# A mixture-of-experts phase with one scatter per pair of experts and a tile for every pair

## The diff under test

Every pair of experts gets a tile of its own for tokens and results, and one gather and one scatter move the 112 partitions of a pair at once (the 16 partitions between the two experts get a row index out of bounds for the scatter). Because one scatter now holds rows of two experts, rows that go to the same token are summed on chip: a 112x112 matrix that tells which rows have the same target is made at the start for each pair, and a matrix product with it sums the weighed results; the second copy of such a token gets an index out of bounds. The weights are held for six pairs instead of four, and the input weights have a semaphore apart from the output weights. The loads of the weights take consecutive rows of the matrix to one partition, so a piece in memory is 7424 bytes long instead of 3712, and 3072 instead of 768; the transposes take every second or every fourth column to match. The loops are unrolled.

```diff
-    SLOTS = 8
-    PAIR_SLOTS = SLOTS // 2
-    GROUPS = EXPERTS // SLOTS
+    PAIRS = EXPERTS // 2
+    HELD = 6
+    EARLY = 4
...
-        x = [sb(f"x{n}", [BOTH, C + EXPERTS]) for n in range(PAIR_SLOTS)]
+        x = sb("x", [BOTH, PAIRS, C + EXPERTS])
...
+        y_sum = sb("y_sum", [BOTH, PAIRS, C])
...
-                    in_at = d["w_gate_up"][expert, :, :].rearrange("e (c p) f -> (e p) c f", p=CHUNK)
-                    out_at = d["w_out"][expert, :, :].rearrange("e (k p) c -> (e p) k c", p=INNER_CHUNK)
...
+        def load_in(engine, m):
+            if m >= HELD:
+                engine.wait_ge(in_made, m - HELD + 1)
+            for e in range(2):
+                engine.dma_start(w_in[2 * (m % HELD) + e][:, :, :],
+                                 d["w_gate_up"][2 * m + e].rearrange("(p c) f -> p c f", c=CHUNKS)).then_inc(w_in_loaded[m % HELD], 16)
+
+        def load_out(engine, m):
+            if m >= HELD:
+                engine.wait_ge(out_made, m - HELD + 1)
+            for e in range(2):
+                engine.dma_start(w_out[2 * (m % HELD) + e][:, :, :],
+                                 d["w_out"][2 * m + e].rearrange("(p k) c -> p k c", k=INNER_CHUNKS)).then_inc(w_out_loaded[m % HELD], 16)
...
-                    if expert >= SLOTS:
-
-                        pool.wait_ge(y_ready.sem, y_ready.after(0, expert - SLOTS))
...
+                def gather(m):
+                    nc.gpsimd.indirect_dma_start(out=x[:, m, :], out_offset=None, in_=z_gates.rearrange("b t c -> (b t) c"),
+                                                 in_offset=bass.IndirectOffsetOnAxis(ap=row_at[:, m, 0:1], axis=0)).then_inc(gathered[m], 16)
+
+                def scatter(m):
+                    pool.wait_ge(y_sum_ready, m + 1)
+
+                    if m:
+                        pool.wait_ge(scattered, 16 * m)
+                    nc.gpsimd.indirect_dma_start(out=result.rearrange("b t c -> (b t) c"), out_offset=bass.IndirectOffsetOnAxis(ap=row_at[:, m, 1:2], axis=0),
+                                                 in_=y_sum[:, m, :], in_offset=None, bounds_check=TOKENS - 1, oob_is_err=False,
+                                                 compute_op=ALU.add).then_inc(scattered, 16)
...
+                for m in range(2 * EARLY):
+                    gather(m)
+                pool.wait_ge(targets_made, 4)
+                for m in range(PAIRS):
+                    if m < PAIRS - 2 * EARLY:
+                        gather(m + 2 * EARLY)
+                    scatter(m)
...
+                def add_same(m):
+                    pe.wait_ge(y_ready, 2 * m + 2)
+                    nc.tensor.matmul(ps_y[:, m % 2, C:2 * C], same[:, m, :], y[:, m % 2, :], start=True, stop=True).then_inc(y_summed, 1)
...
+                for m in range(PAIRS):
+                    if m + 1 < PAIRS:
+                        turn(m + 1)
+                    go_in(m)
+                    if m > 0:
+                        turn_inter(m - 1)
+                    if m > 1:
+                        go_out(m - 2)
+                    if m > 2:
+                        add_same(m - 3)
...
+                for g in range(PAIRS // EARLY):
+                    dve.wait_ge(spread_made, g + 1)
+                    nc.vector.tensor_tensor(same[:, g * EARLY:(g + 1) * EARLY, :], ps_in[:, g // 2, g % 2, 0:EARLY * BOTH].rearrange("p (m s) -> p m s", s=BOTH),
+                                            spread(target, g), ALU.is_equal).then_inc(same_ready, 1)
...
+                def take_sum(m):
+                    dve.wait_ge(y_summed, m + 1)
+                    nc.vector.tensor_copy(y_sum[:, m, :], ps_y[:, m % 2, C:2 * C]).then_inc(y_sum_ready, 1)
```

More of the change, by code:

```diff
@@ L2131, in experts_phase @@
         sem = phase_semaphores(nc, ctx, "pf")
-        def per_pair(label, items=1):
-            return Progress(sem(label), [1] * (items * PAIR_SLOTS))
         ident = sb("ident", [P, P])
[L2137 to L2142, removed]
-        x = [sb(f"x{n}", [BOTH, C + EXPERTS]) for n in range(PAIR_SLOTS)]
+        ones = sb("ones", [BOTH, BOTH])
+        sums = sb("sums", [BOTH, 3, EXPERTS])
+        row = sb("row", [BOTH, PAIRS])
+        lifted = sb("lifted", [BOTH, PAIRS])
+        target = sb("target", [BOTH, PAIRS])
+        twice = sb("twice", [BOTH, PAIRS])
+        same = sb("same", [BOTH, PAIRS, BOTH])
+        row_at = sb("row_at", [BOTH, PAIRS, 2], I32)
+        w_in = [sb(f"w_in{n}", [CHUNK, CHUNKS, 2 * INNER]) for n in range(2 * HELD)]
+        w_out = [sb(f"w_out{n}", [INNER_CHUNK, INNER_CHUNKS, C]) for n in range(2 * HELD)]
+        x = sb("x", [BOTH, PAIRS, C + EXPERTS])
         x_t = [sb(f"x_t{n}", [CHUNK, CHUNKS, BOTH]) for n in range(2)]
@@ L2147, in experts_phase @@
         inter_t = sb("inter_t", [INNER_CHUNK, 2, INNER_CHUNKS * BOTH])
-        y = [sb(f"y{n}", [BOTH, C]) for n in range(PAIR_SLOTS)]
+        y = sb("y", [BOTH, 2, C])
+        y_sum = sb("y_sum", [BOTH, PAIRS, C])
         ps_x = ps("ps_x", [CHUNK, BANK])
@@ new lines, in experts_phase @@
+        targets_made = sem("targets_made")
+        w_in_loaded = [sem(f"w_in_loaded{n}") for n in range(HELD)]
+        w_out_loaded = [sem(f"w_out_loaded{n}") for n in range(HELD)]
+        gathered = [sem(f"gathered{m}") for m in range(PAIRS)]
+        scattered = sem("scattered")
+        x_turned, x_t_ready = sem("x_turned"), sem("x_t_ready")
+        in_made = sem("in_made")
+        silu_ready, inter_ready = sem("silu_ready"), sem("inter_ready")
+        inter_turned, inter_t_ready = sem("inter_turned"), sem("inter_t_ready")
@@ L2174, in rows_of @@
+        out_made, y_ready = sem("out_made"), sem("y_ready")
+        y_summed, y_sum_ready = sem("y_summed"), sem("y_sum_ready")
         def rows_of(e, wide=False):
             return slice(SIDE_AT * e, SIDE_AT if wide and e == 0 else SIDE_AT * e + CAPACITY)
[L2177 to L2182, removed]
+        def load_in(engine, m):
[4 more added lines that the diff above has]
+                                 d["w_gate_up"][2 * m + e].rearrange("(p c) f -> p c f", c=CHUNKS)).then_inc(w_in_loaded[m % HELD], 16)
@@ L2186, in _ @@
             def _(sp):
-                sp.dma_start(sums[:, :, :], slots.rearrange("k (c e) -> c k e", e=EXPERTS)).then_inc(sums_loaded, 16)
+                sp.wait_ge(sums_cleared, 1)
+                for e in range(2):
+                    sp.dma_start(sums[rows_of(e), :, :], slots.rearrange("k (c e) -> c k e", e=EXPERTS)).then_inc(sums_loaded, 16)
                 sp.dma_start(ident[:, :], d["ident"]).then_inc(ident_loaded, 16)
-                def load_weights(g, k, first):
-                    expert = bass.ds(g * SLOTS + k, 1)
-                    in_at = d["w_gate_up"][expert, :, :].rearrange("e (c p) f -> (e p) c f", p=CHUNK)
-                    out_at = d["w_out"][expert, :, :].rearrange("e (k p) c -> (e p) k c", p=INNER_CHUNK)
[L2194 to L2206, removed]
+                for m in range(PAIRS):
+                    load_in(sp, m)
+                    load_out(sp, m)
             @block.gpsimd
             def _(pool):
-                def gather(expert):
-                    n, at = expert // 2 % PAIR_SLOTS, rows_of(expert % 2)
-                    if expert >= SLOTS:
-                        pool.wait_ge(y_ready.sem, y_ready.after(0, expert - SLOTS))
-                    nc.gpsimd.indirect_dma_start(out=x[n][at, :], out_offset=None, in_=z_gates.rearrange("b t c -> (b t) c"),
-                                                 in_offset=bass.IndirectOffsetOnAxis(ap=row_at[:, expert, 0:1], axis=0)).then_inc(gathered[n], 16)
@@ L2218, in scatter @@
[L2218 to L2225, removed]
-                                                 compute_op=ALU.add).then_inc(scattered, 16)
@@ L2228, in _ @@
[L2228 to L2239, removed]
@@ L2259, in go_in, with turn @@
[L2259 to L2264, removed]
+                def turn(m):
+                    pe.wait_ge(gathered[m], 16)
+                    if m > 0:
+                        pe.wait_ge(x_t_ready, m)
+                    for c in range(CHUNKS):
+                        tr = nc.tensor.transpose(ps_x[:, c * BOTH:(c + 1) * BOTH], x[:, m, c:C:CHUNKS], ident[0:BOTH, 0:BOTH])
+                    tr.then_inc(x_turned, 1)
@@ L2265, in go_in @@
+                def go_in(m):
+                    pe.wait_ge(w_in_loaded[m % HELD], m // HELD * 32 + 32)
+                    pe.wait_ge(x_t_ready, m + 1)
+                    if m == 0:
+                        pe.wait_ge(same_ready, PAIRS // EARLY)
+                    if m > 1:
+                        pe.wait_ge(inter_ready, m - 1)
                     for part in range(2):
@@ L2268, in go_in, with turn_inter, go_out @@
                                 at = rows_of(e, True)
-                                mm = nc.tensor.matmul(ps_in[at, n % 2, part, 0:INNER], x_t[n % 2][:, c, at], w_in[2 * n + e][:, c, part * INNER:(part + 1) * INNER],
```

(141 more changed lines are left out.)

64 lines of the change are left out of this document (18 added, 46 removed).

## What the kernel has to compute

```python
xb = x[token_buf].reshape(E, CAP, H)              # E 32, CAP 48, H 192
gu = jnp.einsum('ech,ehf->ecf', xb, W_gate_up)    # per expert 192 x 928
g, u = jnp.split(gu, 2, axis=-1)
inter = jax.nn.silu(g) * u
yb = jnp.einsum('eci,eih->ech', inter, W_down)    # per expert 464 x 192
yb = yb * w_buf.reshape(E, CAP, 1)
routed = jnp.zeros((T, H), x.dtype).at[token_buf].add(yb.reshape(E * CAP, H))
```

## The kernel as it stood

| | |
|---|---|
| time, median of 3 runs | 4838.69 us (4829.95 to 4845.37) |
| profiled execution, its own time | 4847.43 us |
| its span | 4845.9 us |
| granted TensorE clock, mean | 0.931 |
| PE / DVE / ACT / POOL busy | 85% / 69% / 57% / 43% |
| experts phase in the span | from 4551.8 us to the end |
| first multiplication by weights in that phase | 4571.9 us |
| highest DMA rate in one of the page's 40 slices | 247 GB/s |

### Its profile

The page is one execution under the profiler, slowest core; times in us unless marked ns, Lnnn a source line. Parts: engine busy times, 40 slices in busy tenths (PEclk is TensorE's granted clock), DMA queues, the critical chain, the costliest instruction groups (busy, mean ns, idle before and its releaser), DMA issues. The chain is left out here.

```text
span 4845.9 us, 94133 instructions
## 1 busy us (share of the span) xinstructions
PE 4100.6 (85%) x27696; PEld 2614.8 (54%) x27696; DVE 3340.3 (69%) x6628; ACT 2755.2 (57%) x4213; POOL 2105.5 (43%) x1245
## 2 busy tenths in 40 slices
PE   7764999999999999848779899899987999999644
PEld 3322555555555555535534444444446888888421
DVE  8766999999999999936658888888873444344200
ACT  2222888888888888724457777777763333232100
POOL 6446999999999999944410000000001010000022
PEclk9876999999999999968889999999998999999876
DMA  4443222122222222138731111111114111110253
GB/s 139 159 155 105 69 76 62 51 81 69 76 72 73 72 77 68 35 81 247 229 111 47 43 43 43 44 43 43 43 37 103 41 34 37 34 47 15 81 142 90
DMA packets 436852, 377.44 MB, mean 78 GB/s; under 512 B 227731, under 2 KB 339117, under 8 KB 436778
## 3 DMA queue, kind: packets, MB, share of 16 engines
q1 hardware_dynamic: 430090, 360.14, 26.6%
q0 software_dynamic: 6688, 16.41, 1.3%
HBM read 234.56 MB, written 142.33 MB: 78 GB/s over the span
## 5 line engine op out<-in xcount | busy, mean ns | idle before, releaser
L335 DVE CUSTOM_DVE_ANT_0 first_negated<-first_ps_scores,first_masks 128x1024 f32<-128x1024 f32 x768 | 923.2, 1220 | 180.2 <-PE first_ps_scores L248 117.1
L387 ACT ACTIVATE first_probs<-first_negated,first_row_min 128x1024 f32<-128x1024 f32 x768 | 866.0, 1156 | 217.7 <-DVE first_row_min L335 202.3
L260 PE MATMUL first_ps_probs_t<-first_ident,first_probs 128*128 128x128 f32 x6144 | 836.5, 278 | 107.4 <-DVE first_probs_t L344 56.2
L260 PEld LDWEIGHTS first_ps_probs_t<-first_ident,first_probs 128*128 128x128 f32 x6144 | 713.3, 142 | 329.8 <-ACT first_probs L387 119.9
L898 POOL TENSOR_TENSOR lepe_total<-lepe_total,lepe_product 96x1024 f32<-96x1024 f32 x360 | 868.4, 2412 | 2.2
L888 POOL TENSOR_TENSOR lepe_product<-lepe_image,lepe_weights 96x1024 f32<-96x1024 f32 x360 | 698.6, 1942 | 25.9
L335 DVE CUSTOM_DVE_ANT_0 second_negated<-second_ps_scores,second_masks 128x128 f32<-128x128 f32 (+7 forms) x768 | 567.9, 753 | 192.6 <-PE second_ps_scores L248 169.2
L387 ACT ACTIVATE second_probs<-second_negated,second_row_min 128x128 f32<-128x128 f32 (+7 forms) x768 | 590.6, 779 | 120.6 <-DVE second_row_min L335 106.9
L260 PE MATMUL second_ps_probs_t<-second_ident,second_probs 128*128 128x128 f32 x3456 | 523.5, 279 | 63.2 <-ACT second_probs L387 62.8
L248 PE MATMUL first_ps_scores<-first_keys,first_queries 96*128 96x512 bf16 x1536 | 466.6, 385 | 73.1 <-DMA first_keys<-split_k 58.8
L396 ACT COPY first_probs_t<-first_ps_probs_t 128x512 f32<-128x512 f32 x768 | 414.2, 591 | 175.5 <-PE first_ps_probs_t L260 172.1
(11 more groups left out here) (205 smaller groups left out, 5720.2 us busy)
## 6 DMA issues: line engine op xcount, KB each, us to landing
first_masks<-mask SPq DMA_DIRECT2D x96, 512.0 KB, 7.4
pf_w_in<-w_gate_up SPq DMA_DIRECT2D x32, 696.0 KB
split_k<-pa_parts SPq DMA_DIRECT2D x96, 192.0 KB
first_queries<-split_q SPq DMA_DIRECT2D x96, 192.0 KB, 2.6
first_keys<-split_k SPq DMA_DIRECT2D x96, 192.0 KB, 2.7
split_k<-pc_parts SPq DMA_DIRECT2D x96, 192.0 KB, 3.0
second_queries<-split_q SPq DMA_DIRECT2D x96, 192.0 KB
second_keys<-split_k SPq DMA_DIRECT2D x96, 192.0 KB
```

The source lines that it names most:

```text
L260: tr = nc.tensor.transpose(ps_probs_t[:, h % RING, (b - first) * P:(b - first + 1) * P], probs[:, i % 2, b * P:(b + 1) * P], ident[:, :])
L335: nc.vector.tensor_tensor_reduce(negated[:, i % 2, 0:wide], ps_scores[:, i % 2, 0:wide], added, -1.0, 3.0e38, ALU.add, ALU.min, row_min[:, ...
L387: nc.scalar.activation(probs[:, i % 2, 0:wide], negated[:, i % 2, 0:wide], ACT.Exp, bias=row_min[:, i % items:i % items + 1], scale=-1.0). ...
```

## On the chip

The edit saved 1.1% of the run time.

| | before | after |
|---|---|---|
| time, median of 4 runs on one chip | 4835.6 us | 4784.69 us (4778.94 to 4787.59) |
| ratio, with 95% interval | | 0.989 (0.9877 to 0.9902) |
| span of the profiled execution | 4845.9 us | 4782.4 us |
| experts phase, from first record to end | 294.1 us | 236.3 us |
| first multiplication by input weights, after the phase's start | 20.1 us | 14.9 us |

The kernel is 50.9 us faster by the medians. In the two profiles the phase is 57.8 us shorter and the span 63.5 us; the profiled execution of the kernel before took 4847.4 us, 11.8 us more than its median. Part of this scatter lies ahead of the phase, where both kernels are the same: it started at 4551.8 us in one profile and at 4546.1 us in the other, and between 4535.8 and 4553.1 us in all profiles of this study.

What follows compares the result with a forecast made beforehand. The gather loop bounded the kernel before; without it, weights at 200 GB/s run from 4554 to 4725 us, remaining scatters add some 20 us, ending at 4745 us, 101 us earlier. Predicted time 4742 us, range 4708 to 4785.

Steps and rivals of the forecast that it cites:

- the loop through the gather: Experts phase: tile freed after weighing, gather lands 6.6 us later, then TensorE continues; bounds the 16.9 us per pair, removed by the change.
- TensorE's work: Experts phase, one of three remaining streams: 8.3 us of work per pair, about 8.8 us with the sum on chip.
- Scatters: Experts phase, one per pair, each waiting for the one before: 10 us under load, 5 us without; first at about 4598 us.
- Weights: Experts phase, 2.14 MB per pair: longer rows in memory give an estimated 200 GB/s, 10.7 us per pair, 171 us in all.
- unchanged rate of 162 GB/s: Weight stream in the experts phase staying at 162 GB/s, 13.2 us per pair: the end would be near 4780 us.
- Its sum: Experts phase: weights from 4554 to 4725 us, remaining scatters some 20 us, an end at 4745 us, 101 us earlier.

## Looking back

### Why the prediction was right in its direction and twice too large

Main cause of the measured gain: the loop through the gather is gone. In the kernel before, the token tiles of four pairs were reused, so a gather was issued only when a pair was weighed, landed 6.6 us later, and TensorE went on only then, 17.2 us per pair on average. Four tiles did not hide the gather because of TensorE's order: it transposes the tokens of pair m+4 before it multiplies pair m+3, and multiplies pair m by the output weights only after pair m+2 by the input weights. With nothing but a token tile for every pair (and unrolled loops) in the kernel before, the time fell from 4835.5 to 4808.2 us and the phase by 31.7 us. The kernel after has 26.1 us less in the phase than that one. By its parts, 6.6 us lie ahead of the first multiplication, which no longer waits for output weights. 7.8 us come from the fifteen steps, 13.0 instead of 13.5 us each, and 11.7 us from the end. There the chain has four scatters instead of five, but a part is the clock and not the change: TensorE's last work ran at a granted clock of 1.00 in the kernel after (4756 to 4770 us) and at 0.62 in the other (4777.5 to 4790.9 us), where the last multiplications by input weights took 6.43 instead of 3.33 us. These parts were read from the traces and not undone one by one, and the unrolled loops were not tried alone.

Point by point:

- That the loop through the gather bounds the kernel before, and that the change removes it: right. The kernel after waits for weights (68.7 us of TensorE's idle time) and hardly for gathers.
- TensorE's work, forecast at 8.8 us per pair: 8.3 us, and not the bound.
- Scatters, forecast at 10 us per pair under load: they were not in the way. The first went out 67 us after the phase's start, where the forecast had 46. They were mostly issued 13 to 15 us apart, as fast as results came, landed after 6.7 us (median), and only the last three waited for the one before; the last four started 3.4 to 4.1 us apart. The 112 rows cost GpSimd 1.5 us against 1.4 us for 48. The 10 us would have been too few at a higher rate: with the loads of output weights cut so that the weights ran at 231 GB/s, a scatter landed after 11.0 to 13.4 us and they went out 12.8 us apart, behind a step of 9.8 us.
- Weights, forecast at 200 GB/s and 10.7 us per pair because the pieces in memory get longer: this step failed. No run shows 200 GB/s from longer pieces; they came at 168 GB/s and 13.0 us per pair, and at 159 GB/s with the short pieces put back. Sixteen pairs at 2.3 us more are 37 us, the larger part of the 43 us between 4742 and 4784.7 us. What happened is close to the 4780 us that the prediction gave for an unchanged rate of 162 GB/s. (Its sum, an end 101 us earlier, makes 4738 us from the median of 4838.69 us; it stated 4742.)

Why the weights did not get faster: the output weights of an expert lie on 116 partitions, and such a load ran on 4 of the 16 DMA engines, in both kernels. In the trace the DMA share fell to 0.27 at 95 GB/s for a part of each cycle and was full at 269 GB/s in another; in the kernel before it stood at 0.26 and 99 GB/s from 4584 to 4586 us. The row of the table by stretches says so (the last three numbers are the granted TensorE clock, the DMA share and GB/s):

```profile
4584.00:4586.00 2.00, 0.57 (x2) 0.29 (x4) 0.00 (x0) 0.00 (x0) 0.00 (x0) 0.50 0.26 99
```

The four engines had to carry all output weights beside their part of the input weights: 232 pieces of 3072 bytes among four at 137 ns, 7.9 us, and 12 pieces of 7424 bytes each at 471 ns, 5.7 us, together 13.6 us against the step of 13.0. This is an estimate from mean times per piece: the same sum gave 21.6 us where the loads ran on two engines (116 pieces at 137 ns and 12 at 476 ns) and 19.9 were measured. Cutting the same load in 112 and 4 partitions gave a share of 1.04 at 231 GB/s, a step of 9.8 us and 4733.7 us; cutting it in two halves of 58 gave shares down to 0.12, two engines, a step of 19.9 us and 4882.8 us. So a load of output weights ran on four engines with 116 partitions, on two with 58, and on all 16 with 112. Why the number of partitions gives these numbers of engines was not shown.

The length of the pieces was worth less than forecast, but not nothing: with the old order of rows put back in the kernel after, the weights came at 159 instead of 168 GB/s, the step was 14.3 us and the time 4797.0 us. Four pieces of 768 bytes took 180 ns on an engine, one of 3072 bytes 137 ns. That holds while four engines carry the output weights. Where all 16 were at work the length counted for nothing: the kernel before with a token tile for every pair and the output loads cut in 112 and 4 partitions moved 230 GB/s with the short pieces, the kernel after with the same cut 231 GB/s with the long ones. The prediction read 162 GB/s at a DMA share of 0.59 as a stream limited by its packets. A share well below 1 in a stretch where nothing but loads was under way should have been read as engines without work.

### What to carry to other kernels

Where a stretch waits for loads and the mean DMA share is far below 1, look at the share in windows of a few microseconds: here levels of 0.26 to 0.27 and of 0.12 beside full ones were loads on four and on two engines. A load of 116 partitions cut in 112 and 4 took a further 51 us off, as much as the whole change. And ask first what bounds the loop: the same cut in the kernel before, where gathers were the bound, made it 18 us slower: beside the faster loads the gathers that the loop waits for landed after 8.5 instead of 6.6 us. In the kernel after with that cut the scatters, too, landed later, after 11.0 to 13.4 instead of 6.7 us, and became the slower chain, 12.8 us a pair against a step of 9.8.

### What the runs showed of the hardware

- Small transfers from GpSimd landed later beside faster loads. Scatters of 48 rows landed after 2.4 to 2.9 us alone, 6.3 and 6.9 us beside weights at 160 GB/s (kernel before, 4633.04 and 4625.23 us) and 8.7 to 9.3 us beside weights at 230 GB/s (token tile per pair and cut at 112, 4599 to 4657 us). Scatters of 112 rows took 2.6 to 3.4 us alone, 6.7 us (median) beside 168 GB/s and 11.0 to 13.4 us beside 231 GB/s. So the number of rows hardly counted at the lower rates and cost some 3 us at the full one, still far less than two scatters of 48 rows one after the other.
- A load of the same bytes over 16, 4 or 2 engines, each time mixed with the same loads over 16, gave steps of 9.8, 13.0 and 19.9 us.
- Loads over four engines took 137 ns on average for a piece of 3072 bytes (22 GB/s for one engine) and 45 ns for one of 768 bytes (17 GB/s, kernel after with the short pieces). With all 16 engines at work at 231 GB/s the piece of 3072 bytes took 218 ns (14 GB/s for one engine), so a time per piece taken while engines stand idle is too short for the full rate.
- TensorE's 16 multiplications of a pair by input weights took 3.33 us in the last step, 1.8 us after the work before, at a granted clock of 1.00, and 6.34 us from 4693.84 us on, 4.25 us after the work before, where the granted clock of the stretch was 0.51 (4696 to 4700 us). In the kernel after TensorE waited for weights ahead of 15 of the 16 (68.7 us in all), so the lower clock cost nothing there. In the last steps no load is left to wait for, and a slower one lengthens the end: the last 16 took 6.43 us at a granted clock of 0.50 in the kernel before with a token tile for every pair (4777.5 to 4784 us).
